# A chunk's in-projection and taps begin in the chunk but one ahead, and its softplus five half steps sooner

## The edit

The in-projection of a chunk moves from half steps 8 to 11 of the chunk before it to half steps 25 to 28 of the chunk before that (for chunk 1, to half steps 4 to 7 of chunk 0). Its taps, two in each of half steps 10 to 15, come one in each of 27 to 31, 2 and 10 to 13, and two in 9. All four of its silus stand in half step 14. X-projection, softplus and the turning back of the gated halves move five half steps sooner or thereabouts, and the second pair of gate projections moves from 17 and 18 to 21 and 22. The order of the jobs on the shared bank, the load of the transposed input, the store of B and C and the count of side jobs follow. Lines that only add blanks are left out.

```diff
@@ -274,10 +274,11 @@
             side += [("dt", c, 2)] + [("back", c - 1, 2)] * (c > 0)
             side += [("dt", c, 3)] + [("back", c - 1, 3)] * (c > 0)
             side += [("out", c - 1, 0), ("out", c - 1, 1)] * (c > 0)
-            side += [("inx", c + 1, j) for j in range(ND)] * (c < NC - 1)
-            side += [("ct", c), ("res", c, 0), ("res", c, 1), ("res", c, 2), ("res", c, 3), ("back", c, 0)]
-            side += [("xp", c + 1), ("dt", c + 1, 0)] * (c < NC - 1) + [("back", c, 1)]
-            side += [("dt", c + 1, 1)] * (c < NC - 1)
+            side += [("inx", 1, j) for j in range(ND)] * (c == 0)
+            side += [("ct", c), ("res", c, 0), ("res", c, 1)] + [("xp", c + 1), ("dt", c + 1, 0)] * (c < NC - 1)
+            side += [("back", c, 0)] + [("dt", c + 1, 1)] * (c < NC - 1)
+            side += [("back", c, 1), ("res", c, 2), ("res", c, 3)]
+            side += [("inx", c + 2, j) for j in range(ND)] * (c < NC - 2)
         side += [("back", NC - 1, 2), ("back", NC - 1, 3)]
         before = {job: i for i, job in enumerate(side)}
 
@@ -315,11 +316,20 @@
         UNITS = [(turn, k, j) for turn in range(2) for k in range(TOPK) for j in range(4)]
         SPREAD = range(4, 61)
 
+        TAP_AT = (-5, -4, -3, -2, -1, 2, 9, 9, 10, 11, 12, 13)
+        taps_at = {}
+        for n in range(1, NC):
+            for m in range(ND * HALO):
+                q = 32 * (n - 1) + (TAP_AT[m] if n > 1 else 7 + m // 2)
+                taps_at.setdefault(q, []).append((n, m // 6 * 2 + m % 2, m % 6 // 2))
         def side_jobs(q):
 
             r, (turn, step) = q % 32, divmod(q - SHARED, SPERIOD)
-            n = {3: 1, 4: 1, 5: 2, 6: 2, 7: 1, 8: 1, 25: 1, 26: 1, 27: 2, 28: 2, 29: 1, 30: 1}.get(r, 0)
-            n += 2 * (10 <= r < 16) + (r in (16, 17)) + (r in (0, 1) and q >= 32)
+            n = {3: 1, 4: 1, 5: 2, 6: 2, 7: 1, 8: 1, 20: 1, 21: 1, 22: 2, 23: 2, 24: 1, 25: 1}.get(r, 0)
+            n += len(taps_at.get(q, ())) + (r in (16, 17)) + (r in (0, 1) and q >= 32)
             return n + {0: turn > 0, 3: 1, 4: 2, 5: 1, 7: 1}.get(step, 0)
 
         fullest = sorted(SPREAD, key=lambda q: -side_jobs(q))[:len(UNITS) * NT - len(SPREAD)]
@@ -482,9 +492,9 @@
                     load_shared_xnT(2)
                 if s - 2 in unit_ends and unit_ends[s - 2][:2] == (0, TOPK - 1):
                     load_stage(4 + unit_ends[s - 2][2])
-                if r == 20 and c + 2 < NC:
+                if r == 23 and c + 2 < NC:
                     load_xnT(c + 2)
-                elif r == 22 and c + 1 < NC:
+                elif r == 18 and c + 1 < NC:
                     store_bc(c + 1)
 
         @block.tensor
@@ -750,24 +760,22 @@
                     turn_back(c - 1, 2 + r // 2)
                 elif r in (4, 5, 6, 7) and c > 0:
                     out_project(c - 1, (r - 4) // 2, r % 2)
-                elif r in (8, 9, 10, 11) and c + 1 < NC:
-                    in_project(c + 1, r - 8)
                 elif r == 12:
                     turn_weights(c)
                 elif r == 13:
                     gate_project(c, 0)
-                elif r == 17:
+                elif r in (15, 16) and c + 1 < NC:
+                    x_project(c + 1, r - 15)
+                elif r in (17, 19) and c + 1 < NC:
+                    step_project(c + 1, (r - 17) // 2)
+                elif r in (18, 20):
+                    turn_back(c, (r - 18) // 2)
+                elif r == 21:
                     gate_project(c, 2)
-                elif r == 19:
-                    turn_back(c, 0)
-                elif r in (20, 21) and c + 1 < NC:
-                    x_project(c + 1, r - 20)
-                elif r == 22 and c + 1 < NC:
-                    step_project(c + 1, 0)
-                elif r == 23:
-                    turn_back(c, 1)
-                elif r == 24 and c + 1 < NC:
-                    step_project(c + 1, 1)
+                elif r in (25, 26, 27, 28) and c + 2 < NC:
+                    in_project(c + 2, r - 25)
+                if r in (4, 5, 6, 7) and c == 0:
+                    in_project(1, r - 4)
                 if step == 1:
                     shared_in(sc, 3, 0)
                 if tile_at(s, 0) is not None:
@@ -780,7 +788,7 @@
                     turn_rows(tile_at(s, -1))
                 if r == 14:
                     gate_project(c, 1)
-                elif r == 18:
+                elif r == 22:
                     gate_project(c, 3)
             end_rows(0, (0, 1))
             state_sum(NQ - 2)
@@ -1033,44 +1041,43 @@
                         take_out(c - 1, 0)
                 elif r == 7 and c > 0:
                     take_out(c - 1, 1)
-                elif r in (8, 9, 10, 11) and c + 1 < NC:
-                    take_inx(c + 1, r - 8)
                 elif r == 12:
                     take_weights(c)
                 elif r == 14:
                     silu_gate(c, 0)
                     if c + 1 < NC:
-                        silu_u(c + 1, 0)
-                        silu_u(c + 1, 1)
+                        for j in range(ND):
+                            silu_u(c + 1, j)
                     silu_gate(c, 1)
                     exp_and_log()
+                elif r == 16 and c + 1 < NC:
+                    take_xp(c + 1)
+                elif r == 17 and c + 1 < NC:
+                    softplus_split(c + 1, 0)
                 elif r == 18:
+                    take_back(c, 0)
+                    if c + 1 < NC:
+                        softplus_exp(c + 1, 0)
+                elif r == 19 and c + 1 < NC:
+                    softplus_split(c + 1, 1)
+                    softplus_sum(c + 1, 0)
+                elif r == 20:
+                    take_back(c, 1)
+                    if c + 1 < NC:
+                        softplus_log(c + 1, 0)
+                        softplus_exp(c + 1, 1)
+                elif r == 21 and c + 1 < NC:
+                    softplus_sum(c + 1, 1)
+                elif r == 22:
+                    if c + 1 < NC:
+                        softplus_log(c + 1, 1)
                     silu_gate(c, 2)
-                    if c + 1 < NC:
-                        silu_u(c + 1, 2)
-                        silu_u(c + 1, 3)
                     silu_gate(c, 3)
                     exp_and_log()
-                elif r == 19:
-                    take_back(c, 0)
-                elif r == 21 and c + 1 < NC:
-                    take_xp(c + 1)
-                elif r == 22 and c + 1 < NC:
-                    softplus_split(c + 1, 0)
-                elif r == 23:
-                    take_back(c, 1)
-                    if c + 1 < NC:
-                        softplus_exp(c + 1, 0)
-                elif r == 24 and c + 1 < NC:
-                    softplus_split(c + 1, 1)
-                    softplus_sum(c + 1, 0)
-                elif r == 25 and c + 1 < NC:
-                    softplus_log(c + 1, 0)
-                    softplus_exp(c + 1, 1)
-                elif r == 26 and c + 1 < NC:
-                    softplus_sum(c + 1, 1)
-                elif r == 27 and c + 1 < NC:
-                    softplus_log(c + 1, 1)
+                elif r in (25, 26, 27, 28) and c + 2 < NC:
+                    take_inx(c + 2, r - 25)
+                if r in (4, 5, 6, 7) and c == 0:
+                    take_inx(1, r - 4)
             for s in range(NQ, FIRST + PERIOD * (SLOT_TILES - 1) + 6):
                 if tile_at(s, 5) is not None:
                     copy_out(tile_at(s, 5))
@@ -1472,28 +1479,24 @@
                 elif r == 8:
                     make_du(c, 3)
                 elif c + 1 < NC:
-                    if r in (10, 11, 12):
-                        tap(c + 1, 0, r - 10)
-                        tap(c + 1, 1, r - 10)
-                    elif r in (13, 14, 15):
-                        tap(c + 1, 2, r - 13)
-                        tap(c + 1, 3, r - 13)
-                    elif r == 16 and c + 2 < NC:
+                    if r == 16 and c + 2 < NC:
                         keep_halo(c + 1)
-                    elif r == 25:
+                    elif r == 20:
                         rounding(c + 1, 0)
-                    elif r == 26:
+                    elif r == 21:
                         corrected(c + 1, 0)
-                    elif r == 27:
+                    elif r == 22:
                         add_log(c + 1, 0)
                         rounding(c + 1, 1)
-                    elif r == 28:
+                    elif r == 23:
                         make_du(c + 1, 0)
                         corrected(c + 1, 1)
-                    elif r == 29:
+                    elif r == 24:
                         add_log(c + 1, 1)
-                    elif r == 30:
+                    elif r == 25:
                         make_du(c + 1, 1)
+                for chunk, j, k in taps_at.get(q, ()):
+                    tap(chunk, j, k)
             for s in range(NQ, FIRST + PERIOD * (SLOT_TILES - 1) + 4):
```

## The computation

```python
xn = layernorm(x)
# scan branch: d_in = 512 channels, 16 states
x_, res = split(xn @ W_in)
u = silu(causal_conv(x_, conv_w, taps=4) + conv_b)
delta, Bm, Cm = split(u @ W_x)                 # 64, 16, 16
delta = softplus(delta @ W_dt + b_dt)
state = exp(delta * A) * state + delta * Bm * u    # step by step along the tokens
y = (state . Cm + u * D) * silu(res)
scan_branch = y @ W_out
# expert branch: top 3 of 15 experts, and one shared expert, all with gated GELU
return x + scan_branch + sum_of_chosen_experts(xn) + shared_expert(xn)
```

## Baseline

| | us |
|---|---|
| median of three runs | 1345.48 (1345.42 to 1346.89) |
| profiled execution | 1345.71 |
| its span in the trace | 1343.7 |
| VectorE (DVE) busy | 1269.8 (94%) |
| TensorE (PE) busy | 1149.6 (86%) |
| ScalarE (ACT) busy | 984.9 (73%) |
| GpSimd (POOL) busy | 975.9 (73%) |

### Its profile

One profiled execution on the slowest core, in us unless ns is written; L12 is line 12 of the kernel. 1 busy time (PEld: TensorE's weight loads), 2 busy tenths in 40 slices (PEclk: granted clock), 3 DMA queues, 4 the chain that ended last, 5 costly groups with the idle time before them and its releaser, 6 DMA issues. The chain is left out here.

```text
span 1343.7 us, 19774 instructions
## 1 busy us (share of the span) xinstructions
PE 1149.6 (86%) x5800; PEld 871.7 (65%) x5800; DVE 1269.8 (94%) x1689; ACT 984.9 (73%) x1813; POOL 975.9 (73%) x511
## 2 busy tenths in 40 slices
PE   7738999799997989799888989799888989797885
PEld 7414566565665767687666767577666777676764
DVE  6898999989999999999999999999999998999993
ACT  1625666356664889888888888898898898987871
POOL 0216898878877578777878778787788777787885
PEclk8858999899998999899998999999899999999999
DMA  9994556755655677777767676768676676777761
GB/s 337 335 412 167 194 161 222 230 178 179 207 179 162 206 193 228 218 225 191 210 199 221 204 205 210 212 197 227 185 232 204 197 205 205 226 194 212 203 205 16
DMA packets 124506, 281.91 MB, mean 210 GB/s; under 512 B 16928, under 2 KB 66224, under 8 KB 124272
## 3 DMA queue, kind: packets, MB, share of 16 engines
q1 hardware_dynamic: 94240, 231.63, 52.8%
q0 software_dynamic: 29296, 45.88, 14.5%
q10 hardware_dynamic: 864, 3.15, 0.6%
HBM read 222.69 MB, written 61.57 MB: 212 GB/s over the span
## 5 line engine op out<-in xcount | busy, mean ns | idle before, releaser
L1126 POOL TENSOR_TENSOR scanbuf<-scanbuf,spreadbuf 128x1024 f32<-128x1024 f32 x255 | 652.9, 2560 | 239.0 <-DVE y L1200 229.2
L1210 DVE TENSOR_TENSOR_SCAN scanbuf<-scanbuf,state,y 128x512 f32<-128x512 f32 x384 | 468.8, 1261 | 0.0
L897 ACT ACTIVATE scanbuf<-region,am 128x512 f32<-128x512 f32 x512 | 340.3, 715 | 107.4 <-DVE scanbuf L1210 59.0
L1200 DVE TENSOR_TENSOR y<-region,spreadbuf 128x512 f32<-128x512 f32 x512 | 361.8, 750 | 0.0
L703 PE MATMUL y<-ident,scanbuf 128*128 128x128 f32 x2048 | 276.9, 280 | 64.6 <-POOL scanbuf L1126 64.2
L703 PEld LDWEIGHTS y<-ident,scanbuf 128*128 128x128 f32 x2048 | 239.2, 144 | 113.9 <-POOL scanbuf L1126 88.7
L659 PE MATMUL fh<-moebuf,wp 128*128 128x256 f32 x992 | 249.8, 397 | 33.3 <-ACT moebuf L909 32.3
L1137 POOL DMA_INDIRECT out<-moebuf,iy x124 | 226.2, 1824 | 38.9 <-issue 12.2
L659 PEld LDWEIGHTS fh<-moebuf,wp 128*128 128x128 f32 x992 | 189.3, 198 | 85.0 <-ACT moebuf L909 44.1
L1210 DVE TENSOR_TENSOR_SCAN scanbuf<-scanbuf,y 128x512 f32<-128x512 f32 x128 | 148.6, 1200 | 0.3 <-ACT scanbuf L897 0.3
L1114 POOL DMA_INDIRECT slot_inputs<-moebuf,slot x96 | 114.2, 1190 | 21.2 <-issue 20.8
(11 more groups left out here) (145 smaller groups left out, 1453.3 us busy)
## 6 DMA issues: line engine op xcount, KB each, us to landing
spreadbuf<-bc_rows SPq DMA_DIRECT2D x256, 512.0 KB, 4.9
wp<-in_packs SPq DMA_DIRECT2D x62, 514.0 KB, 5.3
moebuf<-slot_inputs SPq DMA_DIRECT2D x62, 258.0 KB, 5.1
wp<-in_packs SPq DMA_DIRECT2D x62, 257.0 KB, 4.9
slot_inputs<-gatedbuf POOLq DMA_DIRECT2D x17, 903.0 KB, 24.8
region<-in_x SPq DMA_DIRECT2D x4, 1024.0 KB, 9.1
xn_rows<-region SPq DMA_DIRECT2D x8, 512.0 KB, 11.8
xa<-in_x SPq DMA_DIRECT2D x8, 512.0 KB, 6.6
```

The source lines that it names most:

```text
L897: e = sa.activation(dA[q % DAR][:, i, :], delta[:, d, :], ACT.Exp, scale=am[:, at:at + 1])
L1126: gp.tensor_tensor(hC[q % 3], h[q % 3], Cb[k % 2], ALU.mult).then_inc(s_hC, 1)
L1200: dv.tensor_tensor(dBu[i][:, :], du[:, d, :], Bb[k % 2][:, i, :], ALU.mult).then_inc(s_dBu, 1)
L1210: dv.tensor_tensor_scan(h[q % 3][:, i, :], dA[q % DAR][:, i, :], dBu[i][:, :], 0.0 if first else state[:, at:at + 1], ALU.mult, ALU.add).t ...
```

## A guess before measuring

VectorE was taken to bound the kernel, its own work unchanged. From 1345.5 us, 10 for stretched drives and 4 for waits came off and 4 for new waits went on: about 1335 us, range 1322 to 1348.

## Measured

Run time went up by 0.85%.

The changed kernel takes 1358.88 us (median of five, 1352.69 to 1363.02), against 1345.42 us before (five, 1343.48 to 1346.89): a recorded ratio of 1.0085 with a 95% interval of 1.0064 to 1.0106 (the two medians alone give 1.0100). The forecast was 1335 us. The profiled execution took 1359.58 us, its span is 1357.6 us.

What follows compares the result with a forecast made beforehand.

Steps and rivals of the forecast that it cites:

- the waits for the softplus that were there: VectorE's waits for the softplus in the kernel before, summing to 13.3 us; the forecast's sum gave them no separate term.
- Stretched drives go, 10 us: Half steps without a job fall from ten to five per chunk; some 1.7 stretched pairs go, 0.85 us each, seven chunks.
- The size of the stretch: Over VectorE's 512 drives, mean 750 ns against 645 ns for half an unobstructed pair: about 54 us of stretch.
- Thinner jobs for TensorE, 4 us won and 4 lost: Thinner TensorE jobs save perhaps 4 us of waits; x-projection in half step 15, behind ScalarE's burst, may cost 4 back.
- The other side: ScalarE's burst delays the second gate's silu, holds TensorE in half step 15: about 2 us per chunk, 1358 us; slower 0.16.

## Afterwards

### Why the prediction was wrong

The forecast was a gain of 10 us to 1335 us. The kernel became 13.5 us slower (1345.42 to 1358.88 us).

**The main cause of the loss has no term in the forecast's sum.** The move puts the first softplus sum of the next chunk into half step 19, and in chunks 0 and 1 the shared expert's four gelus stand there too, ahead of it on ScalarE, between two table loads of 1.28 us. VectorE waited 5.8 and 5.9 us for it in half step 20. With that one softplus sum moved ahead of the gelus the kernel took 1347.55 us instead of 1358.88, which is 11.3 of the 13.5 us. The forecast named the waits for the softplus that were there (13.3 us in ten) and put nothing down for its new place: it did not ask what ScalarE does in the half steps to which the softplus goes, though the code says it: gelus in half steps 3, 11, 19 and 27 of these chunks. The Trainium skill ("ScalarE activation tables: per-element evaluation and per-set limits", What a function is on this engine) says that functions in different sets are one table load of 1283 ns apart; the trace agrees, with 1.28 us each.

It is not the only loss. In chunks 2 to 6, where the shared expert has no gelus, the trace became 6.8 us longer (753.4 to 760.2 us), and 5.1 us of that stayed with the softplus sum moved (758.5 us). VectorE's stretch (the time that its instructions other than scans take above the tenth percentile of their line) rose over the kernel from 64.3 to 79.9 us, while its idle time hardly changed (37.5 and 36.6 us from the first drive on), as other waits went for the two that came. With the softplus sum moved, 17.1 us less idle time than before stood against 18.4 us more stretch, and so that kernel only came back to the time before.

**"Stretched drives go, 10 us."** The forecast took it that with fewer half steps without a job VectorE's drives meet GpSimd less often, worth 10 us. The contention was read rightly, but not what it follows. Drives shrank by 3.5 us only, and taps, casts and halo copies grew by 20 us: GpSimd's late product of h and C stretches the tap, cast, copy or drive that VectorE runs next to it. With the taps two to a half step again, drives took the stretch back (358.3 to 370.6 us) and the time stayed, 1357.45 us. By the code, half steps 9 to 11 hold GpSimd's additions of scan rows to the output, which wait for the scatters and the scatters for them. In the kernel with the softplus sum moved, GpSimd was then made to write these rows to a tensor of their own, without the waits (the output lacks them): the stretch in half steps 9 to 19 of chunks 2 to 6 fell from 27.0 to 9.1 us. The kernel before has 8.1 us there with the waits and 8.0 without. My reading, which no run tests by itself, is that its two taps in each of half steps 10 to 15 gave GpSimd time, and that the change makes these steps too short.

**The size of the stretch.** The forecast took half of a pair's 1.29 us, 645 ns, for an unobstructed drive and so 54 us of stretch. The median drive's own row is 687 ns long, as rows of one engine overlap; against the mean of 750 that is (0.750 - 0.687) x 512 = 32 us. The Trainium skill ("Perfetto Trace Analysis", Optimizing Scalar/DVE Operations) says that an instruction's write-acknowledgement overlaps with the next instruction; the trace agrees, two rows of 0.69 us making a pair of 1.29.

**"Thinner jobs for TensorE, 4 us won and 4 lost."** The forecast set 4 us of shorter waits for TensorE against 4 us of new ones ahead of the x-projection. VectorE's waits for the expert's matmul fell from 12.7 to 10.3 us, less than said. Where both other hindrances were taken away (softplus sum moved, scan rows written to their own tensor), waits for TensorE rose instead, to 16.3 us for the expert's matmul and 11.8 us for the gates. That kernel was 3.1 us faster than the old order with its scan rows written so (1336.49 against 1339.62 us), which the intervals don't separate. As far as these waits tell, TensorE's order is the next limit.

**The other side.** It was named at 1358 us, near the time that came, but by another way: six silus in half step 14 were to hold TensorE's x-projection in half step 15. (Its own terms, 2 us in each of seven chunks, give 1359.5.) TensorE's list of waits after the change has none for ScalarE ahead of an x-projection (before: 5.7 us in three). Its waits for the gates' silus grew, from 11.1 to 14.7 us, but 12.2 of these now lie at the second pair of gate projections, not in half step 15. The number was met by chance.

What stays open: how the 3.1 us divide, and what the other jobs of the new order cost alone. No run undid the move of the in-projection, and none took the waits around the scan rows away with the softplus sum left late.

### What to carry to other kernels

Before moving a job to an earlier step, list what each engine that it passes through already does in that step, in every stage of the kernel; here a job of 0.63 us waited for a burst of 6.05 us ahead of it on the same engine. Put the short instruction that others wait for ahead of the long burst. And stretch caused by a late neighbour did not go with the instruction that bore it: find what makes the neighbour late.

### What the runs showed of the hardware

Each drive, tap, cast or halo copy of VectorE that was clearly stretched beside GpSimd's product of h and C ended at a fixed distance from the product's end, however early it had begun. A drive of the kernel before, for which the median is 0.687 us, and the product beside it:

```profile
664.87 1.53 DVE L1200 TENSOR_TENSOR y<-region,spreadbuf 128x512 f32<-128x512 f32 x1
...
662.87 2.97 POOL L1126 TENSOR_TENSOR scanbuf<-scanbuf,spreadbuf 128x1024 f32<-128x1024 f32 x1
```

The product ended at 665.84 us, the drive 0.57 us later. So did all drives over 0.84 us in both kernels (0.56 to 0.57 us), and taps over 0.89 us alike (0.55 to 0.56 us): they look like instructions that do nearly all of their work after the product. Stretched casts and halo copies ended 0.03 to 0.04 us after it (one cast took 1.85 us; median 0.276 us). The gates, which read one operand from PSUM, did not grow (21.3 us busy in 32 before, 21.4 after). The Trainium skill ("SBUF — State Buffer", Who interferes with whom) says that only the port pair that VectorE shares with GpSimd causes contention, as an exclusive lock, and that a VectorE instruction with two SBUF inputs contends with a GpSimd instruction that reads SBUF; taps and drives, with two such inputs, agree with that, and so do the gates with one.

That moving 0.62 us of ScalarE's work by one place was worth 11.3 us (1358.88 to 1347.55) was not expected by the forecast: two waits of 5.8 and 5.9 us in a kernel of 256 half steps add up to as much.
